# A graph attention kernel: the second projection as three fp16 products, one slot later

### Which function is being tuned?

```python
def gat_layer(x, mask, W, a_src, a_dst, bias, concat):
    xl = (x @ W).reshape(B, N, H, F)
    asrc = jnp.einsum('bnhf,hf->bnh', xl, a_src)
    adst = jnp.einsum('bnhf,hf->bnh', xl, a_dst)
    e = jax.nn.leaky_relu(asrc[:, :, None, :] + adst[:, None, :, :], 0.2)
    e = jnp.where(mask[..., None], e, -1e9)
    attn = jax.nn.softmax(e, axis=1)
    out = jnp.einsum('bsdh,bshf->bdhf', attn, xl)
    ...
mask = (adj > 0) | jnp.eye(N, dtype=bool)[None]
h = elu(gat_layer(x, mask, W1, ..., concat=True))     # x: 8 x 1024 x 256, W1: 256 x 512, 4 heads of 128
h = gat_layer(h, mask, W2, ..., concat=False)         # W2: 512 x 256, 1 head
return _layernorm(x + h)
```

### Which lines change?

The activations hT and the weights w2 are stored as a high and a low fp16 part in the bytes that one fp32 value took, scaled by 128 and by 1024. A block's projection becomes 12 fp16 matmuls (4 heads, 3 products) in place of 4 fp32 ones, and stands one slot later (slots 33 to 39, with two blocks in slot 39; in the last iteration it keeps its slots 32 and 34). VectorE writes the ELU output to z in place of hT; ScalarE then writes its high part into hT, and VectorE the low part: in the same slot in unit 4, one slot later elsewhere. In the first iteration the low parts of heads 2 and 3 are spread over slots 1 to 8 and over the slots before the first projection's (they stood together in slots 3 and 6), the folding of the second layer's attention vectors moves from slots 24 to 31 to slots 13 to 20, and w2 is parted after it. Iteration 0 parts the x of graph 2 in slots 22 to 30 in place of 33 to 39. The check of the ranges takes in w2 and bias1.

```diff
+    L_PARTS_SECOND = (22, 25, 28, 30)
-    L_FOLD2 = 3 * T
+    L_FOLD2 = T + 5
-    L_FIRST_LOW = (None, None, 3, 6)
+    L_FIRST_LOW = (None, None, tuple(range(1, T + 1)), tuple(L - 1 for L in L_PROJ1))
...
             def proj2_blocks(i, L):
                 if not ends(i):
-                    return range(L - S1, L - S1 + 1)
+                    n = L - S1 - 1
+                    return range(max(0, n), T if n == T - 2 else n + 1)
                 return {S1: range(0, GB), S1 + 2: range(GB, T)}.get(L, range(0))
...
-                def project2(i, n):
-                    if split and n == 0 and first(i, 1):
+                def project2_heads(i, n, heads):
+                    dst, block = proj2_bank(i, n)[:, 0:V2W], slice(n * P, (n + 1) * P)
+                    for c in heads:
+                        if not split:
+                            last = nc.tensor.matmul(dst, hT[:, c, block], w2[:, c, :], start=(c == 0), stop=(c == FC - 1))
+                            continue
+                        for k, (h_part, w_part) in enumerate(((0, 1), (0, 0), (1, 0))):
+                            last = nc.tensor.matmul(dst, hTs[:, c, h_part, block], w2s[:, c, w_part, :],
+                                                    start=(c == 0 and k == 0), stop=(c == FC - 1 and k == 2))
+                    return last
+
+                def project2_first_heads(i, n):
+                    if n == 0 and first(i, 1):
                         pe.wait_ge(w2_ready, 1)
                     if n % GB == 0:
-                        pe.wait_ge(hT_ready, i * GROUPS + ((H - 1) * T + n) // GB + 1)
+                        pe.wait_ge(hT_ready, i * GROUPS + ((H - 2) * T + n) // GB + 1)
...
-                    for c in range(FC):
-                        last = nc.tensor.matmul(proj2_bank(i, n)[:, 0:V2W], hT[:, c, n * P:(n + 1) * P], w2[:, c, :],
-                                                start=(c == 0), stop=(c == FC - 1))
-                    last.then_inc(proj2_done, 1)
+                    project2_heads(i, n, range(FC - 1))
+
+                def project2_last_head(i, n):
+                    if n % GB == 0:
+                        pe.wait_ge(hT_ready, i * GROUPS + ((H - 1) * T + n) // GB + 1)
+                    project2_heads(i, n, (FC - 1,)).then_inc(proj2_done, 1)
...
+                def high_part_h(i, g):
+                    q, part = g * GB // T, g % (T // GB)
+                    act.wait_ge(h_ready, i * GROUPS + g + 1)
+                    if g == 0 and not first(i, 1):
+                        act.wait_ge(proj2_done, i * T)
+                    nc.scalar.mul(hTs[:, q, 0, part * GB * P:(part + 1) * GB * P], z[:], HSCALE).then_inc(h_high, 1)
+
+                def high_part_w2():
+                    act.wait_ge(fold2_product, FC * 2)
+                    nc.scalar.mul(w2s[:, :, 0, :], w2_whole, W2SCALE).then_inc(w2_high, 1)
...
                         if l1 and L in elu_slot:
                             elu_exp(i, elu_slot.index(L))
+                        if split and l1 and L - 1 in elu_slot:
+                            high_part_h(i, elu_slot.index(L - 1))
...
+                    if split:
+                        nc.vector.scalar_tensor_tensor(out=z[:], in0=e[:], scalar=-1.0, in1=z[:],
+                                                       op0=ALU.add, op1=ALU.max).then_inc(h_ready, 1)
+                        return
...
+                def low_part_h(i, g):
+                    q, part = g * GB // T, g % (T // GB)
+                    cols = slice(part * GB * P, (part + 1) * GB * P)
+                    dve.wait_ge(h_high, i * GROUPS + g + 1)
+                    nc.vector.scalar_tensor_tensor(out=hTs[:, q, 1, cols], in0=z[:], scalar=HSCALE, in1=hTs[:, q, 0, cols],
+                                                   op0=ALU.mult, op1=ALU.subtract).then_inc(hT_ready, 1)
...
+                        if split and l1 and u == H and L - 1 in elu_slot:
+                            low_part_h(i, elu_slot.index(L - 1))
+                        if split and l1 and u < H and L - 2 in elu_slot:
+                            low_part_h(i, elu_slot.index(L - 2))
```

More of the change, by code:

```diff
@@ L27 @@
 W1SCALE = 1024.0
+HSCALE = 128.0
+W2SCALE = 1024.0
 SPLIT_PARAMETER = 60.0
@@ L123, in build_gat @@
         xTs = xT[:].rearrange("p b c n -> p (b c n)").bitcast(F16).rearrange("p (b k c n) -> p b k c n", b=XQ, k=2, c=KC)
+        hTs = hT[:].rearrange("p h n -> p (h n)").bitcast(F16).rearrange("p (h k n) -> p h k n", h=H, k=2)
+        w2s = w2[:].rearrange("p c v -> p (c v)").bitcast(F16).rearrange("p (c k v) -> p c k v", c=FC, k=2)
+        w2_whole = raw2[:].rearrange("p t v -> p (t v)")[:, 3 * D:3 * D + FC * V2W].rearrange("p (c v) -> p c v", c=FC)
         w1_whole = hT[:].rearrange("p h n -> p (h n)")[:, 0:KC * (HF + NA)].rearrange("p (c n) -> p c n", c=KC)
@@ L168, in build_gat @@
         holds = sb("holds", [P, 1])
-        within = sb("within", [P, 9])
-        parameters = sb("parameters", [P, 3])
+        within = sb("within", [P, 13])
+        parameters = sb("parameters", [P, 2, 3])
+        x_most = sb("x_most", [P, 1])
         x_squares = sb("x_squares", [P, D], F16)
@@ L208, in one_pass @@
             w2_ready = sem("w2_ready")
+            w2_high = sem("w2_high")
+            w2_parted = sem("w2_parted")
+            h_ready = sem("h_ready")
+            h_high = sem("h_high")
             adj_loaded = [sem(f"adj_loaded{k}") for k in range(AR)]
@@ L308, in one_pass @@
             reach = SPLIT_RANGE if split else RANGE
+            unit2 = 1.0 / (HSCALE * W2SCALE) if split else 1.0
             unit1 = 1.0 / (XSCALE * W1SCALE) if split else 1.0
@@ L343, in parts_at @@
                     parts.append((i + 1, XR + L_PARTS.index(L)))
-                if 0 <= i < B - 2 and L in L_PARTS_AHEAD:
-                    parts.append((i + 2, L_PARTS_AHEAD.index(L)))
+                ahead = L_PARTS_AHEAD if i >= 1 else L_PARTS_SECOND
+                if 0 <= i < B - 2 and L in ahead:
+                    parts.append((i + 2, ahead.index(L)))
                 return parts
@@ L567, in start @@
                         load_adj(0, s, -1)
-                    if split:
[L569 to L575, removed]
+                    for dst, src in (
+                        ((w2_whole if split else w2)[:, :, 0:D], W2.rearrange("(c p) n -> p c n", p=P)),
+                        (att2[:, 0:D], att_src2.rearrange("h f -> (h f)").partition_broadcast(P)),
+                        (att2[:, D:2 * D], att_dst2.rearrange("h f -> (h f)").partition_broadcast(P)),
+                    ):
+                        sp.dma_start(dst, src).then_inc(params2_loaded, 16)
+                    if split:
+                        sp.dma_start(bias2[:], b2.partition_broadcast(P)).then_inc(params2_loaded, 16)
                         sp.dma_start(bias1[:], b1.rearrange("(h f) -> f h", f=F),
@@ L813, in body @@
                         if l1 and L >= S1:
-                            for n in proj2_blocks(i, L):
-                                project2(i, n)
+                            blocks = proj2_blocks(i, L)
+                            for n in blocks[0::2]:
+                                two = blocks[n - blocks[0]:n - blocks[0] + 2]
+                                for m in two:
+                                    project2_first_heads(i, m)
+                                for m in two:
+                                    project2_last_head(i, m)
                         if ends(i) and L == L_CHAIN2_LAST - 1:
@@ L890, in copy_raw1 @@
                         act.wait_ge(v1_ready, b * T)
-                        if split and first(b, 2):
-                            act.wait_ge(first_lo, (H - 1) * T)
+                    if split and first(b, 2) and not first(b, 1):
+                        act.wait_ge(first_lo, (H - 2) * T + n + 1)
                     nc.scalar.mul(raw1[:, n, 0:HF // 2], src_a[:, 0:HF // 2], unit1 * VSCALE)
@@ L989, in copy_raw2 @@
                     if split:
-                        nc.scalar.activation(squares[:, 0:D], bank[:, 0:D], ACT.Square, accum_out=norms[:, 1, n:n + 1])
-                    nc.scalar.mul(raw2[:, n, :], bank[:, 0:V2W], VSCALE).then_inc(v2_raw, 1)
+                        nc.scalar.activation(squares[:, 0:D], bank[:, 0:D], ACT.Square, scale=unit2, accum_out=norms[:, 1, n:n + 1])
+                    nc.scalar.mul(raw2[:, n, :], bank[:, 0:V2W], unit2 * VSCALE).then_inc(v2_raw, 1)
                 def body(i, par):
@@ L1004, in body @@
                         if l1 and S1 < L <= SLOTS and not ends(i):
-                            copy_raw2(i, L - S1 - 1)
+                            for n in proj2_blocks(i, L - 1):
+                                copy_raw2(i, n)
                         if l1 and 2 <= L <= S1 + 1:
                             normalise1(i, L - 2)
-                        if ends(i) and L > S1:
-                            for n in proj2_blocks(i, L - 1):
```

(51 more changed lines are left out.)

### What did one profiled run look like?

How to read it: one execution, slowest core, us unless ns; L and a number is a source line. 1 busy time by engine, 2 the same in 40 slices (tenths; PEclk the granted TensorE clock), 3 DMA queues, 4 the chain that set the end, 5 groups by cost and what they waited for, 6 DMA issues and landing times.

```text
span 844.1 us, 24474 instructions
## 1 busy us (share of the span) xinstructions
PE 790.2 (94%) x9337; PEld 722.9 (86%) x9337; DVE 713.3 (85%) x1587; ACT 545.0 (65%) x1666; POOL 162.6 (19%) x235
## 2 busy tenths in 40 slices
PE   7769978999999999999999999999999999999895
PEld 6669967998899988998899988899889988989784
DVE  4797788798988989799888989889887988996395
ACT  4756684777758676776858676676857767554231
POOL 0000000001620046000630126100540016211231
PEclk9779999999999999999999999999999999999998
DMA  8229232335234342454224352453332341330011
GB/s 270 99 58 186 76 98 64 90 127 171 70 108 135 100 144 72 120 145 145 82 91 101 114 176 75 119 160 105 104 105 74 121 164 57 96 102 2 14 38 55
DMA packets 75470, 89.27 MB, mean 106 GB/s; under 512 B 35984, under 2 KB 62288, under 8 KB 75344
## 3 DMA queue, kind: packets, MB, share of 16 engines
q1 hardware_dynamic: 75344, 87.62, 34.7%
HBM read 71.70 MB, written 8.55 MB: 95 GB/s over the span
## 4 chain that ended last, share of the span: by engine, by line
PE 57%; DVE 26%; issue 6%; ACT 4%; POOL 4%; DMA 2%; SPq 0%; POOLq 0%; DVEq 0%; ACTq 0%
PE acc L716 11%; PE acc L718 11%; PE pair_ps L678 11%; PE acc L717 11%; DVE p L1143 7%; PE pair_ps L654 7%; DVE p L1152 6%; DVE v L1362 2%; PE htr_ps L662 2%; DVE hT L1165 2%; DMA y<-in_x_dram 2%; POOL rstd L1071 1%; PE acc L654 1%; POOL rstd L1069 1%; DVE v L1352 1%
## 5 line engine op out<-in xcount | busy, mean ns | idle before, releaser
L716 PE MATMUL acc<-v,p 128*128 128x129 f16 (+1 forms) x2528 | 499.3, 232 | 9.5 <-DVE v L1352 3.4
L718 PE MATMUL acc<-v,p 128*128 128x129 f16 (+1 forms) x2528 | 498.9, 231 | 0.0
L717 PE MATMUL acc<-v,p 128*128 128x129 f16 (+1 forms) x2528 | 498.6, 231 | 0.0
L1143 DVE SCALAR_TENSOR_TENSOR p<-G,ug,mask 128x1024 f32<-128x1024 f32 x248 | 317.3, 1280 | 1.9 <-DMA G<-g_rows 1.9
L716 PEld LDWEIGHTS acc<-v,p 128*128 128x128 f16 x2528 | 250.5, 99 | 19.6 <-DVE v L1352 5.4
L717 PEld LDWEIGHTS acc<-v,p 128*128 128x128 f16 x2528 | 249.4, 99 | 14.0
L718 PEld LDWEIGHTS acc<-v,p 128*128 128x128 f16 x2528 | 247.7, 98 | 6.6
L678 PE MATMUL pair_ps<-w,hT 128*128 128x258 f32 x512 | 123.0, 386 | 9.6 <-DVE hT L1165 7.8
L837 ACT ACTIVATE z<-acc,rden 128x128 f32<-128x128 f32 x256 | 89.2, 368 | 48.3 <-DVE rden L1157 46.7
L1078 POOL TENSOR_TENSOR y<-y,bias 128x256 f32<-128x256 f32 x48 | 42.7, 894 | 390.7 <-DMA y<-in_x_dram 390.2
L678 PEld LDWEIGHTS pair_ps<-w,hT 128*128 128x128 f32 x512 | 94.0, 192 | 24.6 <-DVE hT L1165 9.9
(11 more groups left out here) (171 smaller groups left out, 962.9 us busy)
## 6 DMA issues: line engine op xcount, KB each, us to landing
adj<-in_adj_dram SPq DMA_DIRECT2D x64, 512.0 KB, 4.9
G<-g_rows SPq DMA_DIRECT2D x38, 512.0 KB, 4.1
x_t<-in_x_dram SPq DMA_DIRECT2D x64, 128.0 KB, 3.9
y<-in_x_dram SPq DMA_DIRECT2D x48, 128.0 KB, 4.2
out_dram<-y SPq DMA_DIRECT2D x48, 128.0 KB, 1.7
raw<-in_x_dram SPq DMA_DIRECT2D x16, 128.0 KB, 3.5
out_dram<-raw SPq DMA_DIRECT2D x16, 128.0 KB, 1.8
xT<-x_parts SPq DMA_TRANSPOSE x56, 2.5
```

The lines of the kernel that those rows point to most:

```text
L716: nc.tensor.matmul(dst, p_hi, v_lo, start=(s == 0), stop=False)
L717: nc.tensor.matmul(dst, p_hi, v_hi, start=False, stop=False)
L718: return nc.tensor.matmul(dst, p_lo, v_hi, start=False, stop=(s == T - 1))
L1143: nc.vector.scalar_tensor_tensor(out=p[:, (par + u) % 2, s, :], in0=pair_ps[:] if in_psum else G1[:, u % 2, :], scalar=ug1[:, par, 0, s * ...
```

### What were the times without the change?

| what | value |
|---|---|
| median time of three runs | 844.67 us (840.13 to 845.95) |
| time of the profiled execution | 846.24 us |
| its span | 844.1 us |
| TensorE matmul (PE) busy | 790.2 us, 94% |
| TensorE weight load (PEld) busy | 722.9 us, 86% |
| VectorE (DVE) busy | 713.3 us, 85% |
| ScalarE (ACT) busy | 545.0 us, 65% |
| GpSimd (POOL) busy | 162.6 us, 19% |
| chain that ended last | PE 57%, DVE 26%, issue 6%, ACT 4%, POOL 4%, DMA 2% |

### Faster or slower?

Change in run time: +3.4%.

The kernel after takes 873.58 us (median of four runs, 870.04 to 874.76) against 844.7 us before. The ratio is 1.0335, with a 95% interval from 1.0314 to 1.0356: slower by about 29 us. The profiled execution has a span of 871.0 us against 844.1 us.

A forecast was written before the change was run, and what follows sets the result against it. TensorE was taken to bound the steady iterations, with VectorE not far behind. A gain of 1.2 us an iteration, 10 us for eight, plus 2 us in the first iteration gave 844.7 - 12 = 833 us, 8 in 10 between 820 and 848.

The forecast's parts named there:

- The prices: A projection block on TensorE falls from 1.92 to 1.52 us; VectorE's low parts and ScalarE's high parts cost 694 ns each.
- The charge for the low parts: About half the low parts fall where VectorE is already full; of 3.2 us saved an iteration, 1.2 us come through.
- The step that failed: In the projection, TensorE saves 0.40 us a block, 3.2 us an iteration, 26 us in all; only part comes through.
- a tie: Over an iteration of about 100 us, TensorE would have 95.3 us and VectorE 95.2 us.
- room to catch up: From 402 to 408 us VectorE is busy for 3.92 of 6 us and can catch up there.
- The other side: Where VectorE is full, four low parts delay 4.8 us against 3.2 saved: 1.6 us an iteration, near 857 us; slower, chance 0.15.
- The first iteration: In the first iteration, the spread low parts and the earlier folding gain 2 us.

### Why was the prediction wrong?

The forecast was 833 us, a gain of 12; the kernel takes 873.6 us, 29 us more than before. The main cause is VectorE: it got 64 more instructions, 43.9 us, which lengthen the parts of an iteration that it already filled, and in the part where TensorE got less to do VectorE's list keeps the length as it was. With one ScalarE instruction put later, the kernel took 858.1 us; with the low parts left out as well, 839.6 us. So the low parts cost 18.5 us. A stall at the heads of iterations, which that later instruction removes, costs 15.5 us. Against both stand 5 us, all that is left in the time of TensorE's saving and of the rearranged first iteration.

An iteration is cut here at the reciprocals that VectorE takes behind blocks 0, 7, 15, 23 and 31 of layer 1: the head, then units 1 to 3, which hold layer 1 and most of the next graph's first projection, then unit 4, which holds layer 2 and the second projection.

- **The prices were close.** A projected block was to fall from 1.92 to 1.52 us on TensorE; it fell to 98.0 / 64 = 1.53 us. A low part was put at 694 ns; it took 686 ns. ScalarE's high part was put at 694 ns and took 632 ns.
- **The charge for the low parts was right, too.** Of 3.2 us saved on TensorE in an iteration the forecast let 1.2 us come through, so it charged 2.0 us for low parts that fall where VectorE is already full, about half of them. Four of an iteration's eight stand in units 2 and 3, where VectorE had been busy for 16.16 of 16.3 us and for 14.76 of 14.9 us. These units became 17.1 and 16.1 us long, 2.0 us together, and went back to 16.2 and 14.9 us without low parts. The forecast gave no sum for its 2.0 us, and four times 686 ns are 2.7 us, so that the two agree this well is in part luck.
- **The step that failed** was to set TensorE's whole saving of 3.2 us an iteration against that, on averages over an iteration (TensorE 95.3 us, VectorE 95.2 us, "a tie"). The saving lies in unit 4 alone, and hardly any of it came through. TensorE was busy there for 35.99 of 36.1 us, so it looked like the bound, but VectorE stood right behind it. The stretch with VectorE at 3.92 of 6 us (402 to 408 us in the trace before), which the prediction took for room to catch up, was mostly one wait of 2.05 us for ScalarE's parts of v inside that unit. With the low parts and the stall both gone, unit 4 still took 35.9 us while TensorE needed 33.4. When VectorE was relieved of 4.2 us of mask work as well (graphs 2 to 7 then use the masks of graphs 0 and 1), the unit fell to 33.6 us with TensorE full, and the kernel, whose units 1 to 3 became shorter too, to 816.6 us. So the saving is real, and VectorE hides it. The masks were not taken from the kernel before, to see what that alone is worth there.
- **The other side had the right engine and the right place, but wrong sizes.** The prediction's way to 857 us was 4.8 us of delay an iteration from four low parts, 0.5 us of each being a wait for ScalarE's high part, against the 3.2 us saved: 1.6 us more. VectorE waited for the high parts only 1.3 us in the whole kernel; the four cost 2.0 us, and the saving against them was at most 0.3 us in unit 4. Iteration 2, whose head was as long as before, grew by 2.0 us. That this is near 1.6 us is two errors that nearly cancel.
- **The added VectorE work alone slows the old kernel as well.** The fp32 kernel with one such VectorE instruction behind each ELU took 887.0 us, 41 us more. Its units 2 and 3 grew as in the kernel after (to 17.1 and 16.1 us). But some 14 us of the 41 are waits of TensorE for that instruction at the second projection (21.9 instead of 7.8 us in all), which the kernel after avoids.
- **A term was missing.** The last layer norm of a graph stands on ScalarE in front of the next graph's first projection copy and waits for GpSimd's reciprocal deviation. Before, ScalarE waited there too, for 3.26 us at the head of iteration 4, and TensorE lost 0.32 us by it. After, the result came so late that TensorE stood still for 3.65 us and then ran for some 3 us at a granted clock of 0.50; the heads of iterations 4 and 5 took 17.7 and 18.9 us instead of 13.3. With that one instruction put behind the copy the heads of iterations 2 to 6 took 12.4 us, and the kernel 858.1 us. The stall belongs to the fp16 side of the change: it was there without the low parts too (heads of 17.7 and 17.5 us), and the fp32 kernel with the added VectorE work had no head over 13.8 us from iteration 1 on. The traces show how GpSimd came to be late, if not what set it off: VectorE's input for the last block lay 1.3 us before the first reciprocal in both kernels, but GpSimd's own instructions took longer (1.36 instead of 0.26 us for the block before, 2.22 instead of 0.77 us for this one). Which part of the fp16 side shifts them was not tested. The Trainium skill, page "TensorE: Matmul & The Clock Gate", section "What's actually happening", says that a clock gate follows how busy TensorE has been recently; the clock of 0.50 behind the standstill agrees.
- **The first iteration was worth little.** The prediction put 2 us on its rearranged slots. Its head did shrink from 14.0 to 11.7 us, but the rest of it grew by 3.7 us, and iteration 0 went from 88.9 to 90.2 us. In the kernel without low parts and with the later layer norm it took 87.6 us, so the rearrangement, the fp16 products and the stall's removal together have 1.3 us in it; their shares were not measured one by one.
- **The later slots of the projection were not the harm.** With them put back, the kernel took 885.4 us, 12 us more than with the change whole.

### What carries over to other kernels?

When work is moved from one engine to another, compare the engines in each part of the pipeline and not over a whole iteration: an engine that is 89% busy on average can be full in half of the places where the new work lands. A unit in which one engine shows 100% may have a second engine just behind it, and then what is taken from the first buys almost nothing until the second is relieved as well. And look at what stands in front of a buffer's release on an engine that runs in order: a wait of 3.26 us there cost TensorE 0.32 us before the change, and one of 4.63 us cost it 3.65 us and its full clock after it.

### What did the runs show of the hardware?

GpSimd and VectorE stretch each other. VectorE's L1404 takes 0.67 to 0.69 us, and up to 1.23 us when GpSimd adds the bias to a residual at the same time. From the kernel after, VectorE's line and GpSimd's:

```profile
311.41 1.16 DVE L1404 TENSOR_TENSOR v<-raw,v 128x512 f16<-128x512 f32 x1
```

```profile
311.29 0.73 POOL L1127 TENSOR_TENSOR y<-y,bias 128x256 f32<-128x256 f32 x1
```

Of its 48 instructions 27 overlap such an addition by 0.1 us or more, with a mean of 1.00 us: 21 of them took 0.82 to 1.23 us, and six kept to 0.68 us. The 21 that don't overlap have 0.68 us, and none of them is over 0.69 us. In the kernel before 18 overlapped, and the mean of all was 0.755 instead of 0.859 us. With the change VectorE was thus busy for 48 x 0.104 = 5 us more by stretching. In the other direction, GpSimd's L1122 on 128 numbers has a median of 0.27 us. All 14 of its 56 instructions that start while VectorE runs a weight instruction of layer 1 (L1192) took 0.77 to 2.23 us, and 40 of the 42 others at most 0.31 us. At the head of iteration 4 it took 2.22 us and ended 0.14 us after the second of two such instructions in a row. No run changed this overlap alone. The Trainium skill, page "GPSIMD Engine Reference", section "Specifications", says that GpSimd shares its SBUF interfaces with VectorE and that instructions with two SBUF inputs contend for them; L1404 has two, and the 21 longer ones agree.

A short standstill of TensorE cost more than its length here. After 3.65 us without a matmul at the head of iteration 4, twelve matmuls of the first projection took 2.61 us, where their mean is 86.5 / 672 x 12 = 1.54 us, and the granted clock was 0.50 from 445 to 447 us.
